# Held-back loads, one more block measured early, and one clear of the semaphores at the end of a two-layer transformer with experts

**Profiler page.** The page is one execution under the profiler, slowest core; times in us unless marked ns, Lnnn a source line. Parts: engine busy times, 40 slices in busy tenths (PEclk is TensorE's granted clock), DMA queues, the critical chain, the costliest instruction groups (busy, mean ns, idle before and its releaser), DMA issues. The chain is left out here.

```text
span 1921.5 us, 34629 instructions
## 1 busy us (share of the span) xinstructions
PE 1794.1 (93%) x12658; PEld 1168.2 (61%) x12658; DVE 1429.3 (74%) x2814; ACT 1118.6 (58%) x2216; POOL 529.0 (28%) x682
## 2 busy tenths in 40 slices
PE   8979999999999999799999979999999977999993
PEld 4545444444444444388888855555555566999993
DVE  7869999999999999266677655567566554666664
ACT  4644888888888888622232214555464623655554
POOL 5750000233000001042223112212425243544443
PEclk9976999999999999899999978999999988999997
DMA  4883844565434502023345255545565433555555
GB/s 168 285 252 46 129 72 102 128 146 121 86 57 76 88 18 84 27 67 110 110 164 166 88 187 121 143 100 149 147 155 152 112 112 123 149 145 143 145 115 191
DMA packets 146600, 239.18 MB, mean 124 GB/s; under 512 B 25829, under 2 KB 81158, under 8 KB 146448
## 3 DMA queue, kind: packets, MB, share of 16 engines
q1 hardware_dynamic: 113312, 171.48, 36.2%
q0 software_dynamic: 17024, 34.25, 6.9%
q10 hardware_dynamic: 16112, 31.46, 4.6%
HBM read 137.49 MB, written 96.60 MB: 122 GB/s over the span
## 5 line engine op out<-in xcount | busy, mean ns | idle before, releaser
L989 DVE TENSOR_REDUCE b_mx<-b_PM 128x1 f32<-128x512 f32 x1024 | 620.9, 679 | 21.5 <-PE b_PM L843 21.1
L965 ACT ACTIVATE b_probs<-b_PS 128x512 f32<-128x512 f32 x1000 | 524.1, 607 | 68.2 <-PE b_PS L897 53.0
L843 PE MATMUL b_PM<-b_kst,b_qst 48*128 48x512 f32 x888 | 281.2, 431 | 0.0
L2904 ACT ACTIVATE d_probs<-d_PS 128x512 f32<-128x512 f32 (+3 forms) x384 | 166.4, 497 | 181.6 <-PE d_PS L2807 168.8
L897 PE MATMUL b_PS<-b_qst,b_kst 50*128 50x512 f32 x744 | 257.1, 437 | 1.9
L2943 DVE TENSOR_REDUCE d_mx<-d_PM 128x2 f32<-128x1024 f32 (+1 forms) x192 | 179.8, 950 | 100.1 <-PE d_PM L2759 55.4
L897 PEld LDWEIGHTS b_PS<-b_qst,b_kst 50*128 50x128 f32 x744 | 120.5, 184 | 163.5 <-ACT b_probs L965 147.3
L2859 POOL TENSOR_SCALAR_AFFINE_SELECT d_probs<-d_probs 128x128 f32<-128x128 f32 x256 | 73.9, 302 | 267.5 <-ACT d_probs L2904 262.9
L785 POOL CAST b_mhalves<-b_maxima 128x16 fp32r<-128x16 f32 x32 | 6.3, 196 | 508.1 <-DVE b_maxima L998 508.1
L843 PEld LDWEIGHTS b_PM<-b_kst,b_qst 48*128 48x128 f32 x888 | 141.8, 184 | 5.2
L869 PE MATMUL b_PO<-b_probs,x_v 128*32 128x384 f32 (+2 forms) x2048 | 144.9, 389 | 0.0
(11 more groups left out here) (316 smaller groups left out, 3705.8 us busy)
## 6 DMA issues: line engine op xcount, KB each, us to landing
halves<-a_parts SPq DMA_DIRECT2D x7, 2048.0 KB, 8.6
qk<-c_halves ACTq DMA_DIRECT2D x7, 2048.0 KB
w_w<-L_ffn_fc1T SPq DMA_DIRECT2D x12, 1024.0 KB, 4.9
w_w<-L_ffn_fc2T SPq DMA_DIRECT2D x12, 1024.0 KB, 6.4
b_qst<-halves SPq DMA_DIRECT2D x72, 128.0 KB, 4.4
b_kst<-halves SPq DMA_DIRECT2D x72, 128.0 KB, 7.5
d_qst<-qk SPq DMA_DIRECT2D x36, 256.0 KB, 5.0
d_kst<-qk SPq DMA_DIRECT2D x36, 256.0 KB, 7.3
```

The lines of the kernel that those rows point to most:

```text
L843: mm = pe.matmul(PM[n % MBANKS][:], qst[buf][at, p, first:first + P], kst[buf][at, p, kh * BLK:(kh + 1) * BLK], start=True, stop=True)
L965: act.activation(probs[:, s % RING], score_bank(g, s)[:], ACT.Exp).then_inc(exped, 1)
L989: dve.tensor_reduce(mx[:, half, (r * PAIRS0 + p) * TPH + t, kh:kh + 1], PM[n % MBANKS][:], AX.X, ALU.max)\
L2904: act.activation(probs[:, s % RING, 0:w], PS[bank(s)][:, 0:w], ACT.Exp).then_inc(exped, 1)
```

**Starting point.**

| | before |
|---|---|
| time, median of 3 runs | 1929.99 us (1925.51 to 1931.63) |
| the profiled execution: its own time | 1923.17 us |
| its span, first to last instruction | 1921.5 us |
| TensorE, VectorE, ScalarE, GpSimd busy | 93%, 74%, 58%, 28% |
| HBM read, written | 137.49 MB, 96.60 MB |
| granted TensorE clock, mean | 0.957 |

**Reference program.**

```python
x = _layernorm(x + _L1_attn_ref(x, ...), axis=-1)
# in the experts, for each expert e of the twelve MLPs:
h = gelu(dm @ fc1[e].T + fc1_bias[e]); out_mlp = h @ fc2[e].T + fc2_bias[e]
combined = (gathered * w[:, None]).reshape(N, TOP_K, Hd).sum(axis=1)
out = combined / jnp.where(gate_sums > 0, gate_sums, 1.0)
x = _layernorm(x + out, axis=-1)
```

**Change tried.** SyncE issues the loads of blocks 0 to 3, waits until the four fetches of the last expert's rows have landed, and then issues those of blocks 4 to 7. VectorE measures block 2 and makes the scale of the first pair ahead of the first of the last answers, and takes block 3 behind it. GpSimd normalises four tiles of each eight in place of three. The wait for the last scatters moves from GpSimd to SyncE. The semaphores of a stage go to the list of an outer owner: attention's (b) with its buffers' (s), the feed-forward's (c) with its weights' (u), and those of the whole second layer (d, e, f, r, w) with those shared by both (x), which are cleared at the end of the program.

```diff
 class Alloc:
-    def __init__(self, nc, ctx, phase):
+    def __init__(self, nc, ctx, phase, owner=None):
         self.nc, self.ctx, self.phase = nc, ctx, phase
-        self.sems = []
-        ctx.callback(self.clear)
+        self.sems = owner.sems if owner else []
+        if not owner:
+            ctx.callback(self.clear)
...
-        a = Alloc(nc, ctx, "b")
+        a = Alloc(nc, ctx, "b", stacks.alloc)
...
-        a = Alloc(nc, ctx, "c")
+        a = Alloc(nc, ctx, "c", weights.alloc)
...
-        a = Alloc(nc, ctx, "d")
+        a = Alloc(nc, ctx, "d", shared.alloc)
...
-    POOLS = (3, 6, 7)
+    POOLS = (2, 3, 6, 7)
...
         sp.wait_ge(sent, ALL_ADDS)
         for n in range(BLOCKS):
+            if n == BLOCKS // 2:
+
+                sp.wait_ge(gathered, 16 * ST)
             tokens.load_sums(sp, d, n)
...
         sp.wait_ge(out_done, 16 * BLOCKS)
+        sp.wait_ge(last_out, 16 * ST)
...
                 bounds_check=TOKENS - 1, oob_is_err=False).then_inc(last_out, 16)
-        pool.wait_ge(last_out, 16 * ST)
...
         summarize(0)
         block_of_sums(1)
+        block_of_sums(2)
+        scale(0)
         last_sums(0)
-        scale(0)
-        block_of_sums(2)
+        block_of_sums(3)
         last_sums(1)
-        block_of_sums(3)
         scale(1)
```

More of the change, by code:

```diff
@@ L457, in __init__ @@
     def __init__(self, nc, ctx):
-        a = Alloc(nc, ctx, "x")
+        a = self.alloc = Alloc(nc, ctx, "x")
         top = (nc.sbuf_usable_end - self.BYTES) // 32 * 32
@@ L524, in __init__ @@
     def __init__(self, nc, ctx, shared):
-        a = Alloc(nc, ctx, "s")
+        a = self.alloc = Alloc(nc, ctx, "s")
         self.shared = shared
@@ L1055, in __init__ @@
     def __init__(self, nc, ctx):
-        a = Alloc(nc, ctx, "u")
+        a = self.alloc = Alloc(nc, ctx, "u")
         shapes = {"proj": (CD, DIM), "gate": (CD, HID), "up": (CD, HID), "qkv": (CD, 3 * DIM), "down": (HC, DIM)}
@@ L1568, with __init__ @@
 class Routed:
-    def __init__(self, nc, ctx):
-        a = Alloc(nc, ctx, "r")
+    def __init__(self, nc, ctx, shared):
+        a = Alloc(nc, ctx, "r", shared.alloc)
         self.x3 = a.sb("x3", [P, TILES, DIM])
@@ L1621, with __init__ @@
     SCAN_AT = [LEAD, LEAD, LEAD, LEAD, 2 * LEAD + TPB]
-    def __init__(self, nc, ctx, const, weights, tokens, PM, max_taken, entry):
-        a = Alloc(nc, ctx, "e")
+    def __init__(self, nc, ctx, const, weights, tokens, shared, PM, max_taken, entry):
+        a = Alloc(nc, ctx, "e", shared.alloc)
         self.tokens, self.PM, self.max_taken, self.entry = tokens, PM, max_taken, entry
@@ L2103, with __init__ @@
 class ExpertWeights:
-    def __init__(self, nc, ctx):
-        a = Alloc(nc, ctx, "w")
+    def __init__(self, nc, ctx, shared):
+        a = Alloc(nc, ctx, "w", shared.alloc)
         self.w1 = a.sb("w1", [P, 2, CD, FFN])
@@ L2124, in load_down, with experts @@
         eng.dma_start(self.b2[:, i], d["L1_ffn_fc2_bias"][one].to_broadcast([P, DIM])).then_inc(self.w2_in[i], 16)
-def experts(nc, ctx, d, keep, weights, tokens, banks):
+def experts(nc, ctx, d, keep, weights, tokens, shared, banks):
     ST = CAP // P
@@ L2135, in experts @@
     WARM = (50, 8)
-    a, over = Alloc(nc, ctx, "f"), Overlay(nc, "f")
+    a, over = Alloc(nc, ctx, "f", shared.alloc), Overlay(nc, "f")
     ident = keep["const"][:, C_IDENT:C_IDENT + P]
@@ L2670, in phase_layer1 @@
             a.sem(n) for n in ("scores", "exped", "masked", "pv_done", "out_copied"))
-        route = Routing(nc, ctx, const, weights, tokens, PM, max_taken, entry)
+        route = Routing(nc, ctx, const, weights, tokens, shared, PM, max_taken, entry)
         banks = ([PM[0][:, c] for c in range(CD)], [PM[1][:, 0], PM[1][:, 1], PS[0][:], PS[1][:]],
                  [PS[2][:, 0:DIM], PO[:, 0:DIM]])
-        experts_sp, experts_pe, experts_act, experts_pool, experts_dve, cut_first = experts(nc, ctx, d, keep, weights, tokens, banks)
+        experts_sp, experts_pe, experts_act, experts_pool, experts_dve, cut_first = experts(nc, ctx, d, keep, weights, tokens, shared, banks)
         block = ctx.enter_context(nc.Block())
@@ L2996, in program @@
         with ExitStack() as layer1:
-            weights = ExpertWeights(nc, layer1)
-            tokens = Routed(nc, layer1)
+            weights = ExpertWeights(nc, layer1, shared)
+            tokens = Routed(nc, layer1, shared)
             phase_layer1(nc, d, keep, weights, tokens, shared)
```

**Forecast.** Two things were taken to bound the end: VectorE's wait for the fetched rows, and the closing chain of normalising, last store, scatters, drain and clears. 3.0 + 0.35 + 1.1 + 2.7 + 0.8 = 8.0 us, 1930.0 to 1922.0; range 1917.5 to 1927.0.

**After the run.** The kernel needs nearly the same time, 0.35% less.

| | before | after |
|---|---|---|
| time, median of 20 runs | 1928.97 us (1924.74 to 1932.95) | 1921.88 us (1915.05 to 1930.19) |
| ratio after / before | | 0.9965 (95% interval 0.9954 to 0.9976) |
| the profiled execution: time, span | 1923.17, 1921.5 us | 1920.01, 1918.1 us |
| granted TensorE clock, mean | 0.957 | 0.958 |

The change is faster by 0.35%, 6.8 us by the ratio (4.6 to 8.9). Single runs of one kernel spread over 8 to 15 us, and the first fetch of the last expert's rows, behind which everything changed at the end lies, starts at 1875.82 us in one profile and at 1878.59 in the other. So the two ends are laid over each other at that fetch. From it to the last instruction there are 1921.5 - 1875.82 = 45.7 us before and 1918.1 - 1878.59 = 39.5 after: 6.2 us less.

The account below looks back on a forecast made before the run.

Parts of the forecast that it names:

- VectorE's wait ahead of the last answers: Before the first of the last answers: idle time of 3.38 us shrinks to 0.3, a gain taken as 3.0 us.
- The fetches themselves: Fetches of the last expert's rows: with four loads held back, they should land near 1883.3 instead of 1886.14.
- The held loads: Loads of blocks 4 to 7: issued near 1883.5, some 3.6 us for the first, there before block 4 near 1889.
- The forecast's strongest way to a slower end: At the end: fetches still take 4.9 us, held loads start near 1886.2, collide with output stores, arrive late; time 1929.
- The fourth tile on GpSimd: Normalising at the end: ScalarE keeps four tiles of each pair, so the last store starts about 0.35 us sooner.
- The last wait on SyncE: After the last scatters: GpSimd's drain of 4.43 us begins about 1.1 us sooner with the wait on SyncE.
- The clears at the end: Program end: five of six clears with barriers, about 0.55 us each, go, gaining 2.7 us.
- The stage changes inside: At each of two stage changes inside the program one clear goes, gaining 0.8 us together.

**Why the prediction was right in the total and in its main mechanism, and off in the sizes of its terms.**

The kernel became 6.8 us faster (ratio 0.9965, 0.9954 to 0.9976), at a median of 1921.9 us; 1922.0 had been forecast from 1930.0, as the sum of five terms of 8.0 us. From the start of the first fetch of the last expert's rows to the last instruction the profile shows 45.7 us before and 39.5 after, and some 1.2 us more went at two stage changes inside the program: 7.4 us in all.

**The main cause: VectorE's wait ahead of the last answers is gone.** Before, VectorE stood still for 3.38 us ahead of the first answer of the last expert, since the fetched rows came 4.93 us after the last fetch was issued, while the eight loads of 512 KB shared the DMA engines. With four of the loads held back until the fetches had landed, those 4.93 us became 2.98; with block 2 and the scale of the first pair moved ahead of the answer, VectorE's wait was filled up to 0.14 us. Block 7, the last to be measured, was through 3.8 us sooner after the first fetch (20.4 us in place of 24.3). Each part was run alone: the held loads gave 2.4 us of it, the new order 2.5, so neither would have done it, and their sum overlaps by about 1 us because both eat the same wait.

**The mechanism was forecast, its size was not quite.** The term was put at 3.0 us and measured 3.8. Two delays that the term left out went too. The scale of the second pair used to follow straight behind block 3's moments and waited 0.37 us for ScalarE's square root; in the new order an answer stands between them, and no wait is left. (That also needs the fourth tile on GpSimd: with three tiles back it waited 0.48 us.) And the shift of the first pair took 0.69 us before and 0.17 after, which the change did not aim at (see the last section). The fetches themselves came later than expected. The forecast had them land about 2.1 us after the last one's instruction; GpSimd waited 2.98 us, and 2.45 to 3.47 in the five kernels with held loads. The moved work covered that.

**What bounds this stretch now.** The chain of waits of the changed kernel runs from the first answer (1888.40), which frees the bank that TensorE waits for, through TensorE's matmuls for the last two answers (6.0 us) to the last answer at 1895.07, for which VectorE waits 0.1 us:

```profile
1888.40 0.50 DVE f_y L2508
...
1888.94 3.15 PE d_PS L2284 x24
1892.09 2.89 PE d_PO L2284 x24
...
1895.07 0.48 DVE f_y L2508
```

The forecast did not have this. By it, still more work ahead of the first answer would push the last one back; that was not tried.

**The held loads do not come late.** They were expected before block 4 is wanted; VectorE reached block 4 with no wait, in the changed kernel and with the held loads alone. The forecast's strongest way to a slower end was that the fetches stay slow, and that the held loads come late and collide with the output stores. The fetches did not stay slow: with only the loads held back GpSimd waited 2.6 us for the last of them, not 4.9. The collision came: the stores took 5.1 us in the median in place of 2.8. It cost little, since the end waits for the last store to land, and that one took 3.37 us in place of 2.94.

**The fourth tile on GpSimd: forecast 0.35 us, no gain seen.** This step failed. ScalarE's and GpSimd's share was read rightly: the last tile was normalised 0.3 us sooner with four tiles (23.5 us after the first fetch, against 23.8 with three). But the scatters wait for the landing of the last store, and it took 3.37 us in place of 2.94. With three tiles back in the changed kernel the first scatter started at 27.7 us, with four at 27.8; each is one execution, and 0.3 us is what alike kernels differ by. Why the store took longer was not isolated; the DMA engines had no pause in the 8 us from 1891.

**The last wait on SyncE: forecast 1.1 us, measured 0.6.** GpSimd's drain took 4.43 us when it started after the scatters had landed. It was taken to be of fixed length. Started beside them it took 7.41 us, and ended 5.2 us after the last scatter's instruction in place of 5.8. With only this wait moved back to GpSimd, 4.43 us and 5.8 us returned. The 0.6 us holds over all eight profiles: 5.7 to 5.8 us in five, 5.2 in three.

**The clears at the end: forecast 2.7 us, measured 1.9.** Six clears and barriers took 3.5 us, and the forecast priced the one that stays like one of the six, 0.55 us. It takes more: the range clear over the merged list lasts 721 ns, where the six took 47 to 269 each and 869 together, and the drain in front of it 259 ns, so 1.6 us are left from the end of GpSimd's long drain. What went is mostly the drains and barriers between the clears, not the clearing. With the clears merged and nothing else changed the same 1.6 us were measured, and a ratio of 0.9979 (0.9960 to 0.9998).

**The stage changes inside: forecast 0.8 us, measured 1.2.** VectorE's wait behind the barrier fell from 2.7 to 1.9 us at one and ScalarE's from 2.1 to 1.7 at the other. At the latter TensorE's first matmul came 0.41 us sooner too (2.06 in place of 2.47 us after attention's last store was issued). That all of it reaches the end of the program is not shown by itself: the ratio of the merged clears alone is too wide for that.

So the end came out as forecast partly by luck, because terms that were too large (1.1 + 2.7 + 0.35 against 0.6 + 1.9 + 0) stood beside terms that were too small (3.0 + 0.8 against 3.8 + 1.2). About 3.1 of the 7.4 us in the traces are the clears, 0.6 the moved wait and 3.7 the held loads with the new order, by which the scatters start sooner (27.8 us after the first fetch in place of 31.5). By time alone the split is not as sharp: all but the clears gave 0.9965 (0.9948 to 0.9982), the clears alone 0.9979, each with an interval of 3.3 us or more to either side; the two together would be more than the 0.9965 of the whole change.

**What to carry to other kernels.**

When an engine waits for a small fetch, look at what else the DMA queues carry at that time: bulk loads that nobody needs yet can be held until the fetch has landed, and work that is ready can be moved into the wait; run each alone, as they may share one wait. What is held back runs later, beside something else: look at what that is. Give a merged step its own price rather than that of one of those it replaces, and where a faster engine only issues a store sooner, check the landing of the store before counting the gain. Where the ends of two executions differ by less than their starts scatter, lay the traces over each other at the last common event, and choose it by how well alike kernels agree behind it.

**What the runs showed of the hardware.**

- **Fetches slow down beside bulk loads.** The last of four indirect fetches of 128 rows was waited for 4.6 to 5.2 us (4.93, 4.57 and 5.15 in three kernels) where all eight 512 KB loads had been issued, and 2.5 to 3.5 us where four of them were held back (2.98, 2.62, 3.47, 3.17 and 2.45 us in five kernels). The Trainium skill, "DMA: Bandwidth & Descriptors", section "Queues, rings and completion order", says that each DMA engine takes turns between the queues that it has work for, a packet at a time; the traces agree in that the fetch is delayed and not shut out until the loads are through: before, the DMA engines were 0.99 busy at 377 GB/s over the ten microseconds from 1876, and the fetches landed among the loads.

```profile
1876.00:1886.00 10.00, 9.45 (x65) 8.61 (x63) 6.22 (x21) 7.88 (x14) 4.30 (x4) 1.00 0.99 377
```

(Columns of this stretch of the kernel before: its length, busy us of PE, PEld, DVE, ACT and POOL with counts, granted clock, DMA share, GB/s.)

- **GpSimd's drain behind indirect DMAs is long.** The one at the end took 4.43 us in every profile where it began after the scatters had landed, and 7.41, 7.43 and 7.74 us where it began beside them. It always ended 5.2 to 5.8 us after the last scatter's instruction. Those ahead of the separate clears took 60 to 144 ns. What the long one waits for was not tried.
- **One merged clear cleared little faster than six.** Six range clears took 47 to 269 ns each and 869 together; one over the merged list took 721.

- **A VectorE instruction of 8 elements in a row took 0.17 us or up to 0.69.** The shift of a pair reads two operands from SBUF. Before, it started at 1887.58 and ended at 1888.27, while GpSimd did four adds of 0.70 us each from 1886.14 on, the third of which ends at 1888.24. With the held loads alone it ran from 1887.75 to 1888.23 beside adds of 0.71 us from 1886.07, the third ending at 1888.19. The Trainium skill, "SBUF — State Buffer", section "Who interferes with whom", describes a port pair shared by VectorE and GpSimd that one instruction holds to its end, VectorE's with two SBUF inputs among them; by that rule the shift waits for the add that is running, and these ends agree within 0.04 us. In four more kernels the first pair's shift took 0.30 to 0.68 us beside the adds and ended as close behind one. With the new order alone it came ahead of all adds and took 0.17 us. In the changed kernel it began 0.1 us ahead of an add's end and took 0.17 us; the second pair's, beside GpSimd's scaling, took 0.34. No run took GpSimd's work away to test it.
